# Another static order for a four-layer kernel on one core

**Profile.** How to read it: one execution, slowest core, us unless ns; L and a number is a source line. 1 busy time by engine, 2 the same in 40 slices (tenths; PEclk the granted TensorE clock), 3 DMA queues, 4 the chain that set the end, 5 groups by cost and what they waited for, 6 DMA issues and landing times.

```text
span 3818.3 us, 86916 instructions
## 1 busy us (share of the span) xinstructions
PE 3622.8 (95%) x32576; PEld 2540.8 (67%) x32576; DVE 2628.9 (69%) x5516; ACT 2835.2 (74%) x4951; POOL 990.7 (26%) x1348
## 2 busy tenths in 40 slices
...
GB/s 66 2 3 47 34 14 32 25 24 23 12 43 14 24 33 24 21 14 24 34 24 21 14 32 25 24 34 6 39 14 24 34 23 21 14 26 25 37 12 7
DMA packets 52615, 92.56 MB, mean 24 GB/s; under 512 B 11816, under 2 KB 35312, under 8 KB 51952
## 3 DMA queue, kind: packets, MB, share of 16 engines
...
## 4 chain that ended last, share of the span: by engine, by line
PE 73%; DVE 11%; ACT 7%; POOL 3%; issue 3%; DMA 1%; SPq 1%; DVEq 0%; ACTq 0%; POOLq 0%
PE ps L1277 14%; PE ps L1354 10%; PE ps L1346 9%; PE ps L1289 8%; PE ps L1267 7%; PE ps L1297 3%; PE ps L1236 3%; DVE mx L1649 3%; PE ps L1262 3%; PE ps L1309 2%; ACT pt L1502 2%; DVE pr L1655 2%; PE ps L1245 2%; PE ps L1314 1%; ACT xh L1452 1%
## 5 line engine op out<-in xcount | busy, mean ns | idle before, releaser
L1649 DVE TENSOR_REDUCE mx<-ps 128x8 f32<-128x616 f32 (+1 forms) x704 | 671.6, 954 | 352.3 <-PE ps L1267 335.4
L1502 ACT ACTIVATE pt<-ps 77x512 f32<-77x512 f32 (+1 forms) x1408 | 764.8, 593 | 126.3 <-PE ps L1277 124.3
L1277 PE MATMUL ps<-k_sb,pr 128*77 128x128 f32 (+1 forms) x3776 | 532.0, 280 | 13.5 <-DVE qT L1628 4.4
L1840 POOL TENSOR_TENSOR kx<-kT,in_tiles 128x308 f32<-128x308 f32 (+1 forms) x384 | 313.5, 817 | 808.9 <-PE ps L1267 741.1
L1493 ACT ACTIVATE pr<-pr 128x616 f32<-128x616 f32 (+1 forms) x472 | 393.3, 841 | 149.7 <-DVE pr L1655 149.0
L1346 PE MATMUL ps<-hT,ew 128*128 128x512 f32 x1024 | 488.0, 600 | 7.2 <-ACT kx L1541 2.3
L1277 PEld LDWEIGHTS ps<-k_sb,pr 128*77 128x77 f32 (+1 forms) x3776 | 416.5, 146 | 117.5 <-issue 71.2
L1655 DVE TENSOR_TENSOR pr<-ps,mx 128x616 f32<-128x616 f32 (+1 forms) x472 | 450.3, 954 | 16.2
L1289 PE MATMUL ps<-pt,v 77*16 77x128 f32 (+2 forms) x11264 | 428.5, 276 | 18.4 <-ACT pt L1502 16.2
L1289 PEld LDWEIGHTS ps<-pt,v 77*16 77x16 f32 (+2 forms) x11264 | 255.0, 97 | 218.0 <-issue 118.2
L1511 ACT ACTIVATE og<-ps 128x256 f32<-128x256 f32 x704 | 261.7, 378 | 184.6 <-PE ps L1289 181.7
...
## 6 DMA issues: line engine op xcount, KB each, us to landing
ew<-weights SPq DMA_DIRECT2D x128, 512.0 KB, 4.7
...
```

The lines of the kernel that those rows point to most:

```text
L1277: i = tr(p[0:keys, j * L:(j + 1) * L], probs[s][pl.slot(unit, 3)][:, c:c + keys], ident)
L1502: go_act(pt[s][0:keys, q % 2, :], p[0:keys, :], ACT.Copy).then_inc(probsT_ready.sem, 1)
L1649: link(v_.tensor_reduce(m, tile, AX.X, ALU.max, negate=True))
L1840: tell(pool, g_.tensor_tensor(spread_keys[s][:, pl.slot(step, 2), 0:4 * keys].rearrange("p (h k) -> p h k", h=4), kT[s][:, b * keys:(b + 1 ...
```

**Timings so far.**

- time, median of 3: 3814.2 us (3813.97 to 3821.2)
- the profiled execution: 3820.08 us, its span 3818.3 us
- instructions: 86916
- TensorE matmul busy: 3622.8 us, 95% of the span
- ScalarE busy: 2835.2 us, 74%
- VectorE busy: 2628.9 us, 69%
- GpSimd busy: 990.7 us, 26%
- mean granted TensorE clock: 0.989
- share of the chain that ended last: TensorE 73%, VectorE 11%, ScalarE 7%
- DMA, mean: 24 GB/s

**Task.**

```python
x = L0(x, ctx)     # LN, self attention (16 heads, rotary, causal); LN, cross attention (rotary); LN, MLP 128-512-128 (tanh gelu)
x = L1(x, ctx)     # LN, self attention; LN of x and ctx, cross attention; LN, router, top 2 of 8 experts 128-512-128 (gelu)
x = L2(x, ctx)     # RMS norm, Mamba-2 block (4 heads of 64, state 128, conv of 4); LN, cross attention (8 heads)
x = L3(x, ctx)     # cross attention (16 heads, mask of pairs), residual, LN
return x

# an attention, as in every layer
s = jnp.einsum('blhd,bmhd->bhlm', q, k)
p = jax.nn.softmax(s, axis=-1)
a = jnp.einsum('bhlm,bmhd->blhd', p, v)
x = x + (a @ wo + bo)

# the scan of L2
h = h * dec[:, :, None, None] + u[..., None] * bt[:, None, None, :]
y = jnp.einsum('bhpn,bn->bhp', h, ct)
```

**Patch.** Only numbers that the planner reads are edited: some lengths in `parts`, and the table CHANGES, which goes from 62 entries to 63. The steps, their instructions, buffers and waits are those of before; which stream comes next on an engine, and which bank a step takes, is planned anew.

```diff
@@ -218,19 +218,19 @@
     if kind == "context":
         return [(Y, 3.0)]
     if kind == "stats":
-        return [(V, 1.3), (G, 1.5)]
+        return [(V, 1.3), (G, 2.0)]
     if kind == "apply":
         return [(A, 1.18 if step[1] == NORM_RMS else 1.55)]
     if kind == "norm":
-        return [(P, 0.11 * NB), (A, act(n, 1.2))]
+        return [(P, 0.47), (A, act(n, 1.2))]
     if kind == "final":
         return [(A, 1.55)]
     if kind in ("bias", "bias_mlp"):
         return [(G, 0.15 + 0.28 * NB)]
     if kind == "project":
-        return [(P, pe(wide)), (A, act(wide, 1.0))]
+        return [(P, pe(wide) + 0.04), (A, act(wide, 1.0))]
     if kind == "rope":
-        return [(P, pe(wide, 2)), (V, 0.65 + 0.0033 * wide)]
+        return [(P, pe(wide, 2)), (V, 0.65 + 0.0036 * wide)]
     if kind == "values":
         return [(P, pe(D, NB) + 0.04), (V, 0.72)]
     if kind == "spread":
@@ -242,26 +242,26 @@
     if kind == "soft":
         return [(V, 2.52 if t.own else 1.67), (A, act(8 * keys, 0.5))]
     if kind == "turn":
-        return [(P, 0.47), (A, 0.48)]
+        return [(P, 0.495), (A, 0.48)]
     if kind == "mix":
         return [(P, 0.56), (A, 0.27)]
     if kind == "regroup":
-        return [(P, 0.11 * t.quads + 0.06), (V, 0.62)]
+        return [(P, 0.11 * t.quads + 0.09), (V, 0.62)]
     if kind == "turn_out":
         return [(P, 0.11 * NB + 0.02), (A, act(n, 1.0))]
     if kind == "out":
-        return [(P, pe(D, NB)), (V, 0.72)]
+        return [(P, pe(D, NB) + 0.07), (V, 0.72)]
     return {
         "hidden": [(P, pe(n)), (A, act(n, 1.0))], "mlp": [(P, pe(D, 4 * NB)), (V, 0.72)],
         "route": [(P, 0.81), (V, 0.68), (A, 0.14)],
         "gates": [(V, 3.2), (P, 0.11 * NB), (A, act(n))],
         "expert_bias": [(P, pe(D, NB) + 0.15), (V, 0.72)],
-        "up": [(P, pe(n)), (A, act(n, 1.0))], "down": [(P, pe(D, 4 * NB)), (V, 1.18)],
+        "up": [(P, pe(n)), (A, act(n, 1.0))], "down": [(P, pe(D, 4 * NB) + 0.06), (V, 1.18)],
         "step_size": [(P, 0.81), (V, 0.42), (A, 0.12)], "step_size2": [(V, 3.0)],
-        "z": [(P, pe(DI, 2)), (A, act(n))], "conv": [(P, pe(n)), (V, 3.2), (A, act(n))],
+        "z": [(P, pe(DI, 2) + 0.06), (A, act(n))], "conv": [(P, pe(n)), (V, 3.2), (A, act(n))],
         "rows": [(P, 0.44), (V, 1.47)], "pairs": [(P, pe(L, NB) + 0.08), (V, 0.72)], "decay_in": [(G, 1.07)],
         "decay": [(P, pe(HM * L) + 0.08), (A, act(HM * L))], "weigh": [(G, 1.32)],
-        "scan": [(P, 1.73), (V, 0.72), (G, 1.28)], "gate_stats": [(V, 2.45), (G, 1.04)],
+        "scan": [(P, 1.78), (V, 0.72), (G, 1.28)], "gate_stats": [(V, 2.45), (G, 1.04)],
         "gate_norm": [(G, 2.0)], "turn_gate": [(P, 0.11 * NB), (A, act(n, 0.5))],
         "mamba_out": [(P, pe(D, 2 * NB) + 0.05), (V, 0.72)], "store": [(G, 0.64 * NB), (Y, 0.1)],
     }[kind]
@@ -577,235 +577,130 @@
 AHEAD = {2: 0.2, 4: 0.2}
 STRETCH = 60
 CHANGES = [
-    {0: 5.8, "scores": {P: 1.9}},
-    {"LEAD": 1.02373802},
-    {"LEAD": 1.02373802, 5: 1, "stats": {V: -0.6, G: -1.1}, "spread": {G: 0.4}, "mlp": {V: -0.5}, "z": {P: 3.1}},
-    {"LEAD": 2.45175746, "rope": {P: -0.4, V: -1.4}, "bias": {G: -9.2}, "bias_mlp": {G: 1.8}, "context": {Y: -1.5},
-     "turn_gate": {P: 2.1, A: 1.6}},
...
-     "down": {P: 3, V: 3.9}, "decay_in": {G: 13.2}, "decay": {P: 0.4}, "gate_stats": {V: -4.3, G: -3.5}},
-    {"LEAD": 2.46426163, "STAY": 12.666983, 4: 5.3, 5: 2.7, "rope": {P: -1.4}, "turn": {P: -0.2, A: 0.2},
-     "out": {P: -1.3}, "bias_mlp": {G: -0.7}, "hidden": {P: -0.5, A: -3.1}, "down": {P: 3, V: 3.9},
-     "step_size2": {V: -3.7}, "decay_in": {G: 13.2}, "decay": {P: 0.4}, "gate_stats": {V: -4.3, G: -3.5}},
+    {"LEAD": 0.928713073, "scores": {P: 1.4}, "z": {P: -4.2, A: -4.2}},
+    {"LEAD": 0.928713073, "STAY": 5.34060906, 5: -6.6, "scores": {P: 0.6}, "out": {P: -0.9, V: -0.9},
+     "pairs": {P: 4.6, V: 3.5}, "z": {P: -4.2, A: -4.2}},
+    {"LEAD": 0.928713073, "STAY": 5.34060906, 5: -6.6, "scores": {P: 0.6}, "soft": {V: -0.8, A: -0.8},
+     "out": {P: -0.9, V: -0.9}, "fetch": {Y: 4.6}, "expert_bias": {P: -4.4, V: -4.4}, "step_size": {A: -0.7},
+     "decay_in": {G: 19.5}, "pairs": {P: 4.6, V: 3.5}, "z": {P: -4.2, A: -4.2}},
...
+    {"LEAD": 14.6407971},
+    {5: -1.5, "load": {V: 0.9, Y: 0.9}},
+    {"LEAD": 1.21010622, "STAY": 8.49749322, 0: 3.5, 5: -1.5, "load": {V: 0.9, Y: 0.9}},
+    {"LEAD": 1.21010622, "STAY": 6.98234227, 0: 3.5, 5: -1.5, "load": {V: 0.9, Y: 0.9}, "stats": {V: 1},
+     "values": {P: 12.1, V: 3.7}, "scores": {P: 1.2}, "out": {P: -1.3, V: -1.3}, "rows": {P: 1.8, V: 1.8}},
+    {"LEAD": 1.67587176, "rope": {P: 0.8, V: -0.2}},
 ]
 
 
```

More of the change, by code:

```diff
@@ L587 @@
[L587 to L601, removed]
@@ L616 @@
[L616 to L632, removed]
@@ L633 @@
[L633 to L648, removed]
-     "turn_out": {A: 0.6}, "bias_mlp": {G: -6}, "project": {P: 1.6, A: 3.2}, "fetch": {Y: -0},
-     "route": {P: 0.4, V: 3.7, A: 1.3}, "gates": {A: 5.1}, "step_size": {P: 0.4, V: 6.6, A: 0.5}, "pairs": {P: -2.2},
-     "weigh": {G: -3}, "rows": {P: 4, V: 4}, "gate_stats": {V: -2.3, G: -1.5}, "gate_norm": {G: 2.7},
-     "final": {A: -9.5}},
@@ L653 @@
-    {"STAY": 6.37571095, "load": {V: 1.9, Y: 1.9}, "rope": {V: -2.1}, "values": {P: 9.7, V: 1.6}, "bias": {G: -8.4},
-     "turn_out": {A: 0.6}, "bias_mlp": {G: -6}, "project": {P: 1.6, A: 3.2}, "fetch": {Y: -0},
-     "route": {P: 0.4, V: 3.7, A: 1.3}, "gates": {A: 5.1}, "step_size": {P: 0.4, V: 6.6, A: 0.5},
-     "step_size2": {V: -2.9}, "pairs": {P: -2.2}, "weigh": {G: -3}, "rows": {P: 4, V: 4},
-     "gate_stats": {V: -2.3, G: -1.5}, "gate_norm": {G: 2.7}, "final": {A: -9.5}},
-    {"STAY": 6.37571095, "load": {V: 1.9, Y: 1.9}, "rope": {V: -2.1}, "values": {P: 9.7, V: 1.6}, "bias": {G: -8.4},
-     "turn_out": {A: 0.6}, "bias_mlp": {G: -6}, "project": {P: 1.6, A: 3.2}, "fetch": {Y: -0},
-     "route": {P: 0.4, V: 3.7, A: 1.3}, "gates": {A: 5.1}, "step_size": {P: 0.4, V: 6.6, A: 0.5},
-     "step_size2": {V: -2.9}, "pairs": {P: -2.2}, "weigh": {G: -3}, "rows": {P: 4, V: 4},
-     "gate_stats": {V: -2.3, G: -1.5}, "gate_norm": {G: 2.7}, "final": {A: -9.5}},
@@ L763 @@
-    {"STAY": 1.86138319, "load": {V: 1.2, Y: 1.9}, "rope": {V: -2.1}, "values": {P: 9.7, V: 1.6}, "bias": {G: -5.7},
-     "turn_out": {A: 0.6}, "bias_mlp": {G: -6}, "project": {P: 1.6, A: 3.2}, "fetch": {Y: -0.4},
-     "route": {P: 0.4, V: 3.7, A: 1.3}, "gates": {A: 5.1}, "step_size": {P: 2.4, V: 8.6, A: 2.5},
-     "step_size2": {V: -7.4}, "decay_in": {G: 9.3}, "pairs": {P: -2.2}, "z": {A: -2}, "weigh": {G: -3},
-     "rows": {P: 4, V: 4}, "scan": {G: 0.9}, "gate_stats": {V: -2.3, G: 0.9}, "gate_norm": {G: -4.3},
-     "final": {A: -9.5}},
@@ L781 @@
-    {"STAY": 1.86138319, "load": {V: 1.2, Y: 1.9}, "rope": {V: -2.1}, "values": {P: 9.7, V: 1.6}, "bias": {G: -5.7},
-     "turn_out": {A: 0.6}, "bias_mlp": {G: -6}, "project": {P: 1.6, A: 3.2}, "fetch": {Y: -0.4},
-     "route": {P: 0.4, V: 3.7, A: 1}, "gates": {A: 5.1}, "step_size": {P: 2.4, V: 8.6, A: 2.5},
-     "step_size2": {V: -7.4}, "decay_in": {G: 9.3}, "pairs": {P: -2.2}, "z": {A: -2}, "weigh": {G: -3},
-     "rows": {P: 4, V: 4}, "scan": {G: 0.9}, "gate_stats": {V: -2.3, G: 0.9}, "gate_norm": {G: -4.3},
-     "final": {A: -9.5}},
@@ L787 @@
-    {"STAY": 1.86138319, "load": {V: 1.2, Y: 1.9}, "rope": {V: -2.1}, "values": {P: 9.7, V: 1.6}, "bias": {G: -5.7},
-     "turn_out": {A: 0.6}, "bias_mlp": {G: -6}, "project": {P: 1.6, A: 3.2}, "fetch": {Y: 1.1},
-     "route": {P: 0.4, V: 3.7, A: 1}, "gates": {A: 4.3}, "step_size": {P: 2.4, V: 8.6, A: 2.5},
-     "step_size2": {V: -5.8}, "decay_in": {G: 9.3}, "pairs": {P: -2.2}, "z": {A: -2}, "weigh": {G: -3},
-     "rows": {P: 4, V: 4}, "scan": {G: 0.9}, "gate_stats": {V: -2.3, G: 0.9}, "gate_norm": {G: -4.3},
-     "final": {A: -9.5}},
@@ new lines @@
+    {"LEAD": 0.928713073, "STAY": 5.34060906, 5: -6.6, "scores": {P: 0.6}, "out": {P: -0.9, V: -0.9},
[3 more added lines that the diff above has]
+     "decay_in": {G: 19.5}, "pairs": {P: 4.6, V: 3.5}, "z": {P: -4.2, A: -4.2}},
+    {"LEAD": 0.928713073, "STAY": 5.34060906, 5: -6.6, "spread": {G: -1.9}, "scores": {P: 0.6},
+     "soft": {V: -0.8, A: -0.8}, "turn": {A: 0.5}, "out": {P: -0.9, V: -0.9}, "fetch": {Y: 4.6},
+     "expert_bias": {P: -4.4, V: -4.4}, "step_size": {A: -0.7}, "decay_in": {G: 19.5}, "pairs": {P: 4.6, V: 3.5},
+     "z": {P: -8.5, A: -8.5}, "final": {A: 1.5}},
@@ new lines @@
+    {"LEAD": 0.928713073, "STAY": 5.34060906, 0: -1.4, 5: -6.6, "spread": {G: -1.9}, "scores": {P: 0.6},
+     "soft": {V: -0.8, A: -0.8}, "turn": {A: 0.5}, "out": {P: -0.9, V: -0.9}, "fetch": {Y: 4.6},
+     "expert_bias": {P: -4.4, V: -4.4}, "step_size": {A: -0.7}, "decay_in": {G: 19.5}, "decay": {P: 5.4, A: 5.4},
+     "pairs": {P: 4.6, V: 3.5}, "z": {P: -8.5, A: -8.5}, "final": {A: 1.5}},
+    {"LEAD": 1.03139873, 4: 1.7},
+    {"LEAD": 3.79567125},
+    {"LEAD": 3.84134899, "norm": {P: 0.2}, "rope": {P: -5, V: -6}, "turn": {P: 0.2}, "scan": {G: -4.2}},
```

(40 more changed lines are left out.)

130 lines of the change are left out of this document (42 added, 88 removed).

**Effect.** New time over old: 0.9969, so close to no change.

Over 20 runs each the kernel before took 3820.65 us (median) and the new one 3809.49 us: 11.2 us less, a ratio of 0.9969 with the 95% interval 0.9961 to 0.9977. (The three earlier runs of the kernel before, with the median 3814.2 us, are among its 20, which lie between 3811.06 and 3830.5 us; those of the new one lie between 3795.97 and 3811.63 us.) The profiled spans are 3818.3 us and 3808.2 us. The time of one execution goes with its mean granted clock: of the new kernel's 20, the one of 3795.97 us had 0.994 and the one of 3811.63 us 0.989. At a clock of 0.990, five of those fourteen had spans of 3814.3 to 3820.4 us (mean 3816.8 us) and eight of the new kernel's 3807.9 to 3809.1 us (mean 3808.3 us), so some 8 us of lead stand at the same clock.

A forecast was written before the change was run, and what follows sets the result against it. The prediction took TensorE to bound the kernel nearly everywhere, its matmuls busy 3622.8 of 3819 us. From 3814 us it subtracted 7 us for the middle and 6 us for the ends, giving 3801 us, range 3780 to 3822 us.

The forecast's parts named there:

- The corrected lengths are a few hundredths of a us each on TensorE ... worth little by themselves: Planner's step lengths on TensorE: correcting them makes the plan truer but is worth little; no time in the sum.
- Every matmul stays, so 3622.8 us of busy time stay; only 196 us of idle time can move: TensorE, whole span of 3819 us: a new order can move only idle time and the little lost at lower clock.
- The middle gives 7 us: TensorE's four stretches before 2400 us: idle from 14.3 to 10.5 us each would be 15 us; half counted, 7 us.
- the mark of a good order: Stretch 2400 to 2880 us: TensorE idles 10.5 us, showing what the same steps reach under a luckier order.
- The ends give 6 us: First 60 us and the drain from 3660 us: of 40 us removable idle, a better drain may return 6 us.
- The small waits that it pointed to: TensorE in the long middle: about 3% idle in small waits, such as 18.8 us over 30 waits for transposed rows.
- The way to a slower end: Drain: one stream coming last alone repeats the losses of 3660 to 3720 us; about 3830 us; slower by over 0.2%: 0.14.

The follow-up runs named there:

- those fourteen: Fourteen other executions of the unchanged kernel before, beside the experiments, at clocks of 0.988 to 0.991; five at 0.990 had spans of 3814.3 to 3820.4 us.

**Why the prediction was right, and which of its steps were wrong.**

The prediction said 3801 us, 13 us faster than the 3814.2 us it started from, with 3780 to 3822 us as its range; measured were 3809.5 us and 11.2 us faster. The side and the size hold, the time itself with some luck, for the 20 runs put the kernel before at 3820.65 us, 6.4 us above the start of the sum. Of the way there, this:

**The main cause.** The new order bears the real length of the norm statistics on GpSimd, which take 1.93 us where the old order was planned for 1.5 us. Shown by changing that length on the chip with both orders held: with 1.30 us the two orders are equal (3794.5 and 3795.8 us), with the real 1.93 us the new one leads by 11.2 us, with 2.54 us by 41.8 us. At 1.30 us nothing of the lead is left (the two intervals against the kernel before, 0.9916 to 0.995 and 0.9919 to 0.9956, overlap), so whatever else the new order changed, its 29 fewer table loads on ScalarE among it, does not net out to a gain that these runs resolve. At 1.5 us, the length that the old order was planned for, nothing was measured; on the straight line between 1.30 and 1.93 us the lead there would be about 3 us, an estimate. What is shown is that the lead comes and goes with this length; that the new order bears it because it was planned with 2.0 us is the likely reason, and not shown.

**"The corrected lengths are a few hundredths of a us each on TensorE ... worth little by themselves": the step that failed.** It put no time on the lengths. It looked at TensorE's lengths and passed over the one that moved by 0.5 us, on a chain that runs 160 times. The instruction rows of the kernel before had it: 0.24 + 0.23 + 1.04 + 0.20 us and the gaps between them, 1.94 us. The hundredths were no trifle either: with both orders held, the planner's own arithmetic moves by 13 to 16 us between the two orders for them, and by 20 to 24 us for the statistics. An engine that is 26% busy does not bound the kernel, but its part of a serial chain decides when the next stream's transposes may start. Correcting lengths is not enough, though: the new lengths with the old table took 4190.8 us, and a simple search on the new lengths gave 3894.4 us where the same search on the old ones gave 3847.5 us. "Worth little by themselves" holds to that extent. What the better order owes to the longer search and what to the corrected lengths stays open.

**"Every matmul stays, so 3622.8 us of busy time stay; only 196 us of idle time can move": wrong.** The busy time of the same 32576 matmuls rose to 3637.7 us, and 25 us less idle time brought only 10.1 us. With the old order held and only the statistics' length changed, it went 3612.6, 3622.8, 3640.5 us for 1.30, 1.93, 2.54 us. Of the first step's 10.2 us, 9.5 us are waiting that stands in the busy time, since a matmul behind a gap counts some 0.2 us that otherwise overlap its neighbour; of the second step's 17.7 us, 12.5 us are matmuls at the lower clock. How the new order's 14.9 us divide was not worked out. Busy rows of this kernel cannot be subtracted from the span to get what an order can win; the work done by a given moment can be compared. The Trainium skill, Perfetto Trace Analysis, "Identifying the Most-Contended Engine", says that the share of time with a matmul under way is a poor measure of how near TensorE is to its limit, as matmuls are pipelined; the traces agree, with the 9.5 us of the first step.

**"The middle gives 7 us": right in kind, mis-sized.** The idle time of the four stretches from 480 to 2400 us fell by 18.2 us, where the prediction had 15 us as the bound and halved it. Measured by work begun, the new kernel was 16.4 us ahead at about 1180 us and 20.1 us ahead at about 2500 us. The stretch from 2400 us on, which the prediction took as the mark of a good order, did not improve: the new order lost about 6 us against the old one between 2500 and 3600 us.

**"The ends give 6 us": wrong in sign at the drain.** From about 3600 us to the end the new kernel gave back 14.0 - 10.1 = 3.9 us, with a granted clock of 0.83 against 0.97 in the stretch 3720 to 3780 us. What the start gave cannot be told apart, since the difference between the two orders swings between some -15 and +9 us in the first 600 us. The sum was near by luck: the lead of 20.1 us at 2500 us, more than the 13 us of the whole sum, was nearly halved by the 10 us lost after it, a loss that the sum did not have.

**The small waits that it pointed to** (18.8 us in 30 waits for transposed rows) did go, to 4.0 us in 8. They do not make the lead: they are still there, 18.3 us, in the old order with the statistics shortened to 1.30 us, which runs as fast as the new order with the same statistics.

**The way to a slower end**, a drain that packs worse while the middle stays, came in its first half, at 3.9 us, and was outweighed by the middle.
